# Attention with exponents kept in the banks of scores, and scratch of queries and keys laid out in longer runs

**Profiler page.** One profiled execution on the slowest core, in us unless ns is written; L12 is line 12 of the kernel. 1 busy time (PEld: TensorE's weight loads), 2 busy tenths in 40 slices (PEclk: granted clock), 3 DMA queues, 4 the chain that ended last, 5 costly groups with the idle time before them and its releaser, 6 DMA issues.

```text
span 1061.5 us, 23587 instructions
## 1 busy us (share of the span) xinstructions
PE 979.0 (92%) x8003; PEld 886.9 (84%) x8004; DVE 697.3 (66%) x1665; ACT 478.0 (45%) x1130; POOL 376.4 (35%) x442
## 2 busy tenths in 40 slices
PE   8999759989889898989899889899999899999996
PEld 8999758989889898989899888677777688888885
DVE  6641347888888888888887878867788344454220
ACT  4321234555555555555555455632325144545331
POOL 2000433444353434444354433045464323222322
PEclk9999898999999999999999999999999999999999
DMA  9523697879798988889798987375539697588332
GB/s 307 173 81 79 182 255 163 206 188 200 183 207 192 198 193 186 200 193 204 178 215 204 225 200 199 109 246 86 100 106 248 154 336 226 140 253 260 82 78 38
DMA packets 122277, 193.02 MB, mean 182 GB/s; under 512 B 18560, under 2 KB 78144, under 8 KB 122176
## 3 DMA queue, kind: packets, MB, share of 16 engines
q1 hardware_dynamic: 113440, 170.67, 62.2%
q0 software_dynamic: 8736, 21.02, 9.3%
HBM read 152.59 MB, written 44.30 MB: 185 GB/s over the span
## 4 chain that ended last, share of the span: by engine, by line
PE 80%; issue 8%; DVE 7%; DMA 3%; POOL 1%; ACT 1%; POOLq 0%; SPq 0%; DVEq 0%; ACTq 0%
PE bank L1759 18%; PE bank L750 16%; PE bank L741 12%; PE bank L713 9%; PE bank L1597 8%; PE bank L789 6%; PE bank L803 3%; PE bank L870 3%; DVE cTr L602 2%; PE bank L1665 2%; DMA out_x<-x 1%; DVE nmax L668 1%; DVE pT L282 1%; PE bank L1631 1%; PE bank L778 1%
## 5 line engine op out<-in xcount | busy, mean ns | idle before, releaser
L395 POOL TENSOR_TENSOR cT_l<-cTr,cT_h 128x512 fp32r<-128x512 f32 x128 | 167.6, 1310 | 306.6 <-ACT cT_h L469 306.6
L517 ACT ACTIVATE prob<-bank,nmax 128x257 f32<-128x257 f32 x256 | 122.2, 477 | 251.1 <-DVE nmax L668 251.0
L668 DVE TENSOR_REDUCE nmax<-bank 128x1 f32<-128x257 f32 x256 | 107.8, 421 | 98.1 <-PE bank L870 98.0
L660 DVE TENSOR_SCALAR prob<-prob,rsums 128x256 f32<-128x256 f32 x256 | 165.2, 645 | 9.1
L741 PE MATMUL bank<-cT_h,wkv_h 128*128 128x256 f32 x512 | 156.0, 305 | 5.4 <-POOL cT_l L395 5.4
L750 PE MATMUL bank<-wkv_h,cT_h 128*128 128x256 f32 x512 | 154.4, 302 | 0.0
L741 PE MATMUL bank<-cT_h,wkv_l 128*128 128x256 f32 x512 | 145.6, 284 | 0.0
L741 PE MATMUL bank<-cT_l,wkv_h 128*128 128x256 f32 x512 | 145.6, 284 | 0.0
L750 PE MATMUL bank<-wkv_h,cT_l 128*128 128x256 f32 x512 | 144.2, 282 | 0.0
L750 PE MATMUL bank<-wkv_l,cT_h 128*128 128x256 f32 x512 | 144.0, 281 | 0.0
L789 PE MATMUL bank<-ident,prob 128*128 128x128 f32 x512 | 100.7, 278 | 41.7 <-DVE pT L282 40.0
(11 more groups left out here) (215 smaller groups left out, 2252.5 us busy)
## 6 DMA issues: line engine op xcount, KB each, us to landing
kcat<-k_scratch SPq DMA_DIRECT2D x128, 258.0 KB, 4.2
cx<-in_context SPq DMA_DIRECT2D x128, 256.0 KB, 6.9
raw<-in_expert_w SPq DMA_DIRECT2D x48, 512.0 KB, 7.4
qcat<-q_scratch SPq DMA_DIRECT2D x128, 128.0 KB, 6.5
k_scratch<-kT_h SPq DMA_DIRECT2D x32, 258.0 KB, 2.6
k_scratch<-kT_l SPq DMA_DIRECT2D x32, 258.0 KB, 2.7
x_in<-in_x SPq DMA_DIRECT2D x16, 512.0 KB, 8.1
expert_raw<-in_expert_w SPq DMA_DIRECT2D x16, 512.0 KB, 10.0
```

Of the source, the lines that this page charges most:

```text
L395: pool.tensor_tensor(rest, cTr[m % 2][:, :, :].rearrange("p a n -> p (a n)"), high.bitcast(F32), ALU.subtract).then_inc(cT_l_ready, 1)
L517: act.activation(prob[1 - par][:, s, 0:SK], s_ps[s % 2][:, 0:SK], ACT.Exp, bias=nmax[:, 1 - par, s:s + 1], accum_out=sums[:, 1 - par, s:s ...
L660: dve.tensor_scalar(prob[a % 2][:, i, 0:2 * P], prob[a % 2][:, i, 0:2 * P], rsums[:, i:i + 1], None, ALU.mult).then_inc(prob_ready, 1)
L668: dve.reduce_max(nmax[:, 1 - par, s:s + 1], s_ps[s % 2][:, 0:SK], AXX, negate=True).then_inc(max_done, 1)
```

**Old kernel.**

- time, median of 3 runs: 1054.83 us (1052.51 to 1059.51)
- the profiled execution, its time and its span: 1063.08 us, 1061.5 us
- PE busy: 979.0 us, 92%
- DVE busy: 697.3 us, 66%
- ACT, POOL busy: 478.0 us, 376.4 us
- PE in 190 to 730 us (the attention steps): 493 of 540 us
- share instruction (L660, DVE), 256 times: 165.2 us, mean 645 ns
- maximum from the bank (L668, DVE), 256 times: 107.8 us, mean 421 ns
- exponents (L517, ACT), 256 times: 122.2 us, mean 477 ns
- keys: store of 258 KB / load of 258 KB, issue to landing: 2.6 to 2.7 us / 4.2 us
- mean DMA share in 400 to 600 us: 0.86 at 197 GB/s

**Computes.**

```python
def _L0_xattn_ref(query, key, value, Wq, Wk, Wv, Wo):
    rep = NUM_HEADS // NUM_KV_HEADS            # 32 // 8 heads of 32
    q = (query @ Wq).reshape(b, sq, NUM_HEADS, HEAD_DIM).transpose(0, 2, 1, 3)
    k = (key @ Wk).reshape(b, sk, NUM_KV_HEADS, HEAD_DIM).transpose(0, 2, 1, 3)
    v = (value @ Wv).reshape(b, sk, NUM_KV_HEADS, HEAD_DIM).transpose(0, 2, 1, 3)
    k = jnp.repeat(k, rep, axis=1)
    v = jnp.repeat(v, rep, axis=1)
    scores = jnp.einsum('bhqd,bhkd->bhqk', q, k) * scale
    probs = jax.nn.softmax(scores, axis=-1)
    out = jnp.einsum('bhqk,bhkd->bhqd', probs, v)
    return out.transpose(0, 2, 1, 3).reshape(b, sq, DIM) @ Wo
x = x + _L0_xattn_ref(_layernorm(x), ctx, ctx, Wq, Wk, Wv, Wo)   # ctx is 32 x 257 x 1024
...
```

**Patch.** The exponents are written back into the bank of scores, three banks take turns (bank 0 beside 4 and 5), and VectorE reads the bank when it makes the shares. A score then waits for the shares of three scores before it, where it waited for the exponents of two before. The scratch tensors have 32 rows, a row for each place in a head, with the runs of four heads behind one another. A store is made in four parts of 32 partitions; a load reads one run from each row. Banks 0 and 1 of the later products become banks 1 and 2, and the banks of transposes in the later part become 0 and 3.

```diff
+        s_ps = [banks[4], banks[5], banks[0]]          # was banks[4:6]
+        def scores(a, i, columns=SK):
+            return s_ps[(NG * a + i) % 3][:, 0:columns]
...
-                    sp.dma_start(q_dram[part, g * GB:(g + 1) * GB].rearrange("b p n -> p b n"),
-                                 qs[g % 2][part][:, :, :, :].rearrange("p b m q -> p b (m q)").bitcast(F32)).then_inc(q_stored[g % 2], 16)
+                    for r in range(4):
+                        sp.dma_start(q_dram[part, g * GB:(g + 1) * GB, :, r * GT:(r + 1) * GT].rearrange("b d n -> d b n"),
+                                     qs[g % 2][part][r * DH:(r + 1) * DH, :, :, :].rearrange("p b m q -> p b (m q)").bitcast(F32)).then_inc(q_stored[g % 2], 16)
...
-                    sp.dma_start(qcat[c * DH:(c + 1) * DH, par, :, :].rearrange("d (g j) n -> d g (j n)", g=4).bitcast(F32),
-                                 q_dram[c // 2, b].rearrange("(g d) n -> d g n", g=4)).then_inc(qcat_loaded[par], 16)
+                    sp.dma_start(qcat[c * DH:(c + 1) * DH, par, :, :].rearrange("d s n -> d (s n)").bitcast(F32), q_dram[c // 2, b]).then_inc(qcat_loaded[par], 16)
...
-                    sp.dma_start(k_dram[part, par], kT[part][:, par, :, :].rearrange("p j n -> p (j n)").bitcast(F32)).then_inc(k_stored[part], 16)
+                    for r in range(4):
+                        sp.dma_start(k_dram[part, par, :, r * 2 * SKP:(r + 1) * 2 * SKP],
+                                     kT[part][r * DH:(r + 1) * DH, par, :, :].rearrange("p j n -> p (j n)").bitcast(F32)).then_inc(k_stored[part], 16)
...
-                        sp.dma_start(kcat[par][c * DH:(c + 1) * DH, :, :].rearrange("d (g j) n -> d g (j n)", g=4).bitcast(F32),
-                                     k_dram[part, par].rearrange("(g d) n -> d g n", g=4)).then_inc(kcat_loaded[par], 16)
+                        sp.dma_start(kcat[par][c * DH:(c + 1) * DH, :, :].rearrange("d s n -> d (s n)").bitcast(F32), k_dram[part, par]).then_inc(kcat_loaded[par], 16)
...
-                        act.activation(prob[1 - par][:, s, 0:SK], s_ps[s % 2][:, 0:SK], ACT.Exp, bias=nmax[:, 1 - par, s:s + 1],
+                        act.activation(scores(b - 1, s), scores(b - 1, s), ACT.Exp, bias=nmax[:, 1 - par, s:s + 1],
                                        accum_out=sums[:, 1 - par, s:s + 1]).then_inc(exp_done, 1)
...
-                dve.tensor_scalar(prob[a % 2][:, i, 0:2 * P], prob[a % 2][:, i, 0:2 * P], rsums[:, i:i + 1], None, ALU.mult).then_inc(prob_ready, 1)
+                dve.tensor_scalar(prob[a % 2][:, i, 0:2 * P], scores(a, i, 2 * P), rsums[:, i:i + 1], None, ALU.mult).then_inc(prob_ready, 1)
...
-                        if NG * (b - 1) + s >= 2:
-                            pe.wait_ge(exp_done, NG * (b - 1) + s - 1)
-                        pe.matmul(s_ps[s % 2][:, 0:SKP], qcat[:, (b - 1) % 2, cat_index(s), :], kcat[(b - 1) % 2][:, cat_index(s), :],
+                        if NG * (b - 1) + s >= 3:
+                            pe.wait_ge(prob_ready, NG * (b - 1) + s - 2)
+                        pe.matmul(scores(b - 1, s, SKP), qcat[:, (b - 1) % 2, cat_index(s), :], kcat[(b - 1) % 2][:, cat_index(s), :],
                                   start=True, stop=True).then_inc(s_done, 1)
...
-    q_dram = scratch("q_scratch", [2, B, P, GT], F32)
-    k_dram = scratch("k_scratch", [2, 2, P, 2 * SKP], F32)
+    q_dram = scratch("q_scratch", [2, B, DH, 4 * GT], F32)
+    k_dram = scratch("k_scratch", [2, 2, DH, 4 * 2 * SKP], F32)
```

More of the change, by code:

```diff
@@ L237, in attend @@
         clT_ps, kvlT_ps, kvl_ps = banks[0][:, 0:KC * B], banks[0][:, KC * B:KC * B + P], banks[1][:, 0:P]
-        k_ps, v_ps, s_ps = banks[2], banks[3], banks[4:6]
+        k_ps, v_ps, s_ps = banks[2], banks[3], [banks[4], banks[5], banks[0]]
         turn_ps = banks[6][:, 0:2 * P]
@@ L335, in load_qcat @@
                 par, g = b % 2, b // GB
-                sp.wait_ge(q_stored[g % 2], 32 * (g // 2) + 32)
+                sp.wait_ge(q_stored[g % 2], 128 * (g // 2) + 128)
                 for c in range(4):
-                    sp.dma_start(qcat[c * DH:(c + 1) * DH, par, :, :].rearrange("d (g j) n -> d g (j n)", g=4).bitcast(F32),
-                                 q_dram[c // 2, b].rearrange("(g d) n -> d g n", g=4)).then_inc(qcat_loaded[par], 16)
+                    sp.dma_start(qcat[c * DH:(c + 1) * DH, par, :, :].rearrange("d s n -> d (s n)").bitcast(F32), q_dram[c // 2, b]).then_inc(qcat_loaded[par], 16)
             def load_wo(c):
@@ L359, in _ @@
                     sp.wait_ge(ready, b + 1)
-                    sp.dma_start(k_dram[part, par], kT[part][:, par, :, :].rearrange("p j n -> p (j n)").bitcast(F32)).then_inc(k_stored[part], 16)
+                    for r in range(4):
+                        sp.dma_start(k_dram[part, par, :, r * 2 * SKP:(r + 1) * 2 * SKP],
+                                     kT[part][r * DH:(r + 1) * DH, par, :, :].rearrange("p j n -> p (j n)").bitcast(F32)).then_inc(k_stored[part], 16)
                 for part in range(2):
-                    sp.wait_ge(k_stored[part], 16 * b + 16)
+                    sp.wait_ge(k_stored[part], 64 * b + 64)
                     for c in (part, part + 2):
-                        sp.dma_start(kcat[par][c * DH:(c + 1) * DH, :, :].rearrange("d (g j) n -> d g (j n)", g=4).bitcast(F32),
-                                     k_dram[part, par].rearrange("(g d) n -> d g n", g=4)).then_inc(kcat_loaded[par], 16)
+                        sp.dma_start(kcat[par][c * DH:(c + 1) * DH, :, :].rearrange("d s n -> d (s n)").bitcast(F32), k_dram[part, par]).then_inc(kcat_loaded[par], 16)
                 if b == 0:
@@ L368, in _ @@
             for part in range(2):
-                sp.wait_ge(k_stored[part], 16 * B)
+                sp.wait_ge(k_stored[part], 64 * B)
             load_wo(KC - 1)
@@ L399, in place_last_keys @@
                 if b >= 2:
-                    pool.wait_ge(k_stored[0], 16 * b - 16)
-                    pool.wait_ge(k_stored[1], 16 * b - 16)
+                    pool.wait_ge(k_stored[0], 64 * b - 64)
+                    pool.wait_ge(k_stored[1], 64 * b - 64)
                 for part in range(2):
@@ L458, in q_high @@
                 if g >= 2:
-                    act.wait_ge(q_stored[g % 2], 32 * (g // 2))
+                    act.wait_ge(q_stored[g % 2], 128 * (g // 2))
                 for u in units:
@@ L520, in _ @@
                         if b >= 2:
-                            act.wait_ge(k_stored[0], 16 * b - 16)
+                            act.wait_ge(k_stored[0], 64 * b - 64)
                         act.wait_ge(k_done, b + 1)
@@ L530, in _ @@
                         if (b - 2) % (NT // 2 * BT) == 0:
-                            act.wait_ge(q_stored[(b - 2) // (NT // 2 * BT)], 64)
+                            act.wait_ge(q_stored[(b - 2) // (NT // 2 * BT)], 256)
                         for j in range(2):
@@ L545, in _ @@
                             if c == KC - 1:
-                                act.wait_ge(k_stored[0], 16 * B)
+                                act.wait_ge(k_stored[0], 64 * B)
                             act.wait_ge(chunk_loaded[c], 32)
@@ L586, in q_low @@
                 if g >= 2:
-                    dve.wait_ge(q_stored[g % 2], 32 * (g // 2))
+                    dve.wait_ge(q_stored[g % 2], 128 * (g // 2))
                 for u in units:
@@ L667, in _ @@
                         dve.wait_ge(s_done, NG * (b - 1) + s + 1)
-                        dve.reduce_max(nmax[:, 1 - par, s:s + 1], s_ps[s % 2][:, 0:SK], AXX, negate=True).then_inc(max_done, 1)
+                        dve.reduce_max(nmax[:, 1 - par, s:s + 1], scores(b - 1, s), AXX, negate=True).then_inc(max_done, 1)
                     if next_one and s in (0, 2, 4):
@@ L680, in _ @@
                         if b >= 2:
-                            dve.wait_ge(k_stored[1], 16 * b - 16)
+                            dve.wait_ge(k_stored[1], 64 * b - 64)
                         dve.wait_ge(kT_h_ready, b + 1)
@@ L777, in first_product @@
                     for m, (a, b) in enumerate(PASSES):
-                        o = pe.matmul(banks[h][:, :], sh.ot_first[a][:, k, :], wo_s[b][k][:, h * 512:(h + 1) * 512],
+                        o = pe.matmul(banks[1 + h][:, :], sh.ot_first[a][:, k, :], wo_s[b][k][:, h * 512:(h + 1) * 512],
                                       start=(k == 0 and m == 0), stop=(k == KC - 1 and m == 2))
@@ L971, in finish @@
         expert, opened, number, place, splits, only = (sb(name, [1, COLS], F32) for name in ("expert", "opened", "number", "place", "splits", "only"))
-        o_ps, t_ps, r_ps, g_ps, e_ps = banks[0:2], banks[2:4], banks[4:6], banks[6], banks[7]
-        y_ps = [banks[0:2], banks[4:6]]
+        o_ps, t_ps, r_ps, g_ps, e_ps = banks[1:3], [banks[0], banks[3]], banks[4:6], banks[6], banks[7]
+        y_ps = [banks[1:3], banks[4:6]]
```

**After the run.** New time over old: 1.0334, so slower.

The change made the kernel slower: 1091.20 us as the median of 4 runs (1086.67 to 1092.97), against 1054.54 us before; the ratio is 1.0334, with a 95% interval of 1.0284 to 1.0384. The profiled execution took 1092.97 us, with a span of 1091.4 us where it was 1061.5 us. The execution profiled before had taken 1063.08 us, 8.5 us more than the median, so the two traces differ by 29.9 us of the 36.7 us between the medians.

What follows compares the result with a forecast made beforehand. TensorE was taken to set the time in the attention steps, apart from one stall a step; 1054.8 - 45 (stall and slowed transposes) + 9 (keys) gave about 1019 us, range 1002 to 1042.

Steps and rivals of the forecast that it cites:

- The stall: Attention steps: TensorE's waits behind the share instruction, 38.0 us, go, with some 7 us of slowed transposes: 45 us.
- The term that failed: Keys' store and load in each attention step: charged 0.3 us a step, about 9 us over 31 steps.
- Six more issues: Keys' store, eight issues for two: at 0.34 us each, up to 2.0 us more from keys to next scores.
- The slack: Keys land near 517.0 us, the score needs them at 518.42: 1.4 us to take up most of the delay.
- Longer runs: Loads of keys from the new scratch: longer runs may shorten the landing of about 4.2 us; no size given.
- The way named for ending slower: Eight small stores land late, keys come 4 us late, 2.5 us a step net, about 1080 us; slower: chance 0.06.

**Why the prediction was wrong.**

It forecast 1019 us, a gain of 36 us, and the kernel took 1091.2 us where it had taken 1054.5 us.

**The main cause.** The keys of each step are stored to DRAM and loaded back for the next one, on one issuing queue. The change made the stores eight issues in place of two, and the loads stand behind them: half of them in the queue, and half because they wait for the last stores to land. With the banks changed and nothing else the kernel took 1035.07 us; with each store of keys split into four parts besides, in the old layout, it took 1089.59 us, and with two parts 1055.69 us (on another chip, where the kernel before took 1058.53 us). The splitting into four costs 54.5 us, more than the change of banks brings (18 us, 1053.22 to 1035.07 us). Most of it is paid at the first score of each step, which waited 18.6 us in all with the banks alone and 55.4 us with the split; in the whole change it is 56.6 us where the kernel before had 6.6 us.

**The stall: right in its mechanism.** The prediction said that the share instruction (the scaling of the exponents on VectorE), which took 2.39 us beside GpSimd's work, would take 0.41 us from the bank, and that 38.0 us of TensorE's waits for it would go. They went (2.1 us are left), and the share takes 483 to 487 ns in every one of its runs. The Trainium skill (SBUF — State Buffer, "SBUF: two separate sides") calls the port pair shared by VectorE and GpSimd an exclusive lock, in which the loser "fully blocks"; the trace agrees, in that the held share ended at 505.24 us, just after GpSimd's second instruction in a row had ended at 505.08 us. Every share of over 1 us from 190 to 600 us ended likewise, 0.15 to 0.16 us after one of GpSimd's. With the keys' wait out of the way (a quarter of the queries loaded) the kernel took 1015.4 us against 1058.5 us, a gain of 43 us where 45 us had been put down for the stall, though that kernel also moves fewer bytes.

**The term that failed: the keys, charged with 9 us.** Splitting the stores of keys alone cost 54.5 us. Three things in the term were wrong.
- Six more issues "at 0.34 us each" were put at up to 2.0 us. One issue is 0.42 to 0.43 us in the median of the stores after and up to 1.7 us: in 20 of 25 steps one of the eight took over 1 us, where it was 1 step of 25 before. So the last store is issued 3.5 us later (4.62 us after ScalarE has written the high part of the keys, not 1.16) and the last load 2.4 us later (6.87, not 4.48). What draws single issues out is open.
- The slack, from the landing of the keys to the first score that needs them, was put at 1.4 us, by adding the page's 4.2 us for a load to the end of the issue. That figure is the median of one load among four under way together. The last of the four landed 4.85 us after the end of the issue, and the slack was 0.6 us.
- Longer runs were thought able to shorten the landing. They did not: the loads took 4.5 us where they had taken 4.2 us, and 4.4 us with short runs beside stores in four parts. One packet of 8256 bytes took 565 ns in the mean; four of 2064 bytes (of loads and stores mixed) had taken 482 ns before, and 558 ns beside stores in four parts.

By its own figures (2.0 less 1.4) the prediction should have charged 0.6 us a step and charged 0.3 us; the waits of the first score are 1.95 us each, 56.6 us in 29.

The Trainium skill (DMA: Bandwidth & Descriptors, "Rules for kernel authors") says of two transfers to disjoint halves of the partitions "Don't bother" and to use one transfer of 128 partitions. The runs agree, and here the split costs time: 1035.07 us with one transfer, 1055.69 us with halves (on the other chip) and 1089.59 us with quarters.

**The sum treated two waits of one loop as independent.** It took 45 us off and put the keys on top. With the new scratch alone the kernel took 1080.1 us and the stall had vanished without any change to the share: the shares no longer met two instructions of GpSimd in a row. That the wait of some 2 us a step moved them is likely from the times of the rows, and was not tried by itself. So under the new stores the change of banks had nothing left to gain, and the two parts came to 1091.2 us together. In the other direction, once the stall is gone the step is shorter, the load of queries still runs when the keys are stored, and the keys land 1.0 us later (10.34 us for 9.33 us after the high keys are written): with the banks alone this leaves 18.6 us of waits.

**The clock** was not in the sum. At or just behind eight of the 29 waits of the first score TensorE was granted 1.2 GHz for a time, and the clock over the attention steps was 0.97 to 0.98 for 1.00. That is about 15 us of the 29.9 us by which the span grew, an estimate from the granted clock; TensorE's busy time grew by 18.3 us.

The way named for ending slower, eight small stores that make the keys late, is what happened, though the small stores did not land slowly (1.8 to 2.0 us each, where the large ones took 2.6 to 2.7 us) but were issued late. Its price of 1080 us does not follow from its own figures, since 2.5 us a step over 31 steps are 77 us, or about 1132 us; that 1080 us lies near the 1091.2 us measured is luck. Its chance of 0.06 was too small for a path with 0.6 us of slack.

**What to carry to other kernels.**

Count the issues on a queue that lies in a loop-carried path (store, wait, load, use) and multiply by the length that an issue has in that place, the drawn-out ones included: six at 0.42 us would be 2.5 us, and the last store came 3.5 us later. Splitting a transfer to make its runs longer can cost more than the runs return. Take the slack of such a path from the landing of its last transfer and not from the median of one. When a stall is taken out, ask what the shorter loop lets collide next: here the banks brought 18 us, and 43 us once three quarters of another load, which stood in the way of the store, were left out.

**What the runs showed of the hardware that was not expected.**

- Runs four times as long brought no faster transfer: 8256-byte packets took 565 ns in the mean, or 14.6 bytes per ns of packet time. The 2064-byte packets took 120 ns in the kernel before (17.1 bytes per ns) and 139 ns with stores in four parts (14.8 bytes per ns), so beside the same stores long and short runs are about equal.
- A wait of 2.2 us in an otherwise dense stretch was followed by matmuls at 1.2 GHz (0.21 us apart for 0.12), while the 1.55 us stalls before, one in nearly every step, left the clock at 1.00. The length of the wait alone does not decide it: one of 2.46 us in the kernel after and one of 3.54 us in the kernel before left the clock at its upper level.
- A share read from SBUF takes 355 ns in the median (645 ns in the mean, with those that GpSimd holds up), and 484 ns from the bank: slower when free, but the same each time (at most 487 ns). The Trainium skill (VectorE: DVE Perf Modes, "Why PSUM operands drop a tier") says that fp32 from PSUM runs at the basic rate since PSUM gives VectorE one read port; the order of the two medians agrees with that.
